# A two-layer graph network: some gathered rows of layer 0 copied from a transposed x kept in SBUF

## What was changed

The first phase also writes the transposed x into `table_t`, on ScalarE (all of the first 8 batches, half of each later one) and VectorE (the other half). From the second stretch of 16 groups on, three of the four columns of the 16th group of layer 0 are not gathered from `table0`: their 48 chunks of eight columns are copied out of `table_t`, 28 by ScalarE and 20 by VectorE, and TensorE multiplies them with `W_msg[:128]`. The counts move to a strip of 1088 elements, shifted once a batch; `sums` is cleared batch by batch; near the end of layer 0 ScalarE copies the new table from `sums` into `table_t`. The edge numbers of the columns go through DRAM in the first phase and are loaded in one DMA.

```diff
-COLS = 4
+PAD = GROUP - FIRST_N * J
+COUNTS = 2 * GROUP + WINDOW
+CLEAR = COUNTS - PAD
+COLS = (3, 4)
+OWN_FROM = (1, 0)
+KEEP = 5
+LATER = 8
...
+                    def keep_x(i, k):
+
+                        part = part_of(i, k)
+                        js = range(J) if k < LATER else range(J // 2)
+                        act.copy(nodes_of(table_t, st.item(i, k), part)[:, js.start:js.stop, :],
+                                 ps_x[k % 2][:, js.start:js.stop, 0:part]).then_inc(table_ok, 1)
...
-                    st.run(act, BATCHES, [(0, copy_x), (0, clear_sums)], beside=weights)
-                    act.wait_ge(zero_ok, BATCHES)
-                    act.dma_start(row, sums[0:1, :]).then_inc(row_in, 16)
-                    act.wait_ge(row_in, 16)
+                    act.copy(sums[:, 0:CLEAR], spread(nil[:], [P, CLEAR])).then_inc(zero_ok, 1)
+                    st.run(act, BATCHES, [(0, copy_x), (0, keep_x)], beside=weights)
...
             def is_own(k):
 
-                return own is not None and k % PACE == PACE - 1 and k < OWN_GROUPS * PACE
+                return own is not None and k % PACE == PACE - 1 and OWN_FROM[layer] * PACE <= k < OWN_GROUPS * PACE
...
-                return J - (COLS if is_own(k) else 0) - (1 if has_single(k) else 0)
+                return J - (cols if is_own(k) else 0) - (1 if has_single(k) else 0)
...
             def filler(n):
 
+                if layer == 0:
+                    return dve if n % 12 in (1, 4, 6, 9, 11) else act
                 return dve if n % 8 in (1, 4, 6) else act
...
+                if is_own(k):
+                    nth = (own_group(i, k) - OWN_FROM[layer] + 1) * cols
+                    pe.wait_ge(filled_act, nth)
+                    pe.wait_ge(filled_dve, nth)
+                for j in range(J):
+                    kept = is_own(k) and j >= J - cols
+                    last = pe.matmul(ps_p[k % 2][:, j, :], eaT[:, k % 2, j, :], wm[:, 1, :], start=True,
+                                     stop=not (head or kept))
+                    if kept:
+                        last = pe.matmul(ps_p[k % 2][:, j, :], cols_t[:, j - (J - cols), :], wm[:, 0, :], start=False, stop=True)
...
+                whole = J - cols if is_own(k) else J
+                if whole < J:
+                    dve.tensor_tensor(msg[:, k % 4, whole:J, :], ps_p[k % 2][:, whole:J, :],
+                                      spread(bcv[:, BM:BM + 1, :], [P, J - whole, D]), ALU.add)
+                dve.tensor_tensor(msg[:, k % 4, 0:whole, :], ps_p[k % 2][:, 0:whole, :], rows[:, 0:whole, :], ALU.add
+                                  ).then_inc(add_ok, 1)
...
-                    to = row[:, bass.ds(first, WINDOW)]
+                    to = row[:, bass.ds(first, WINDOW)] if counts is None else counts[:, bass.ds(place, WINDOW)]
...
+                    stages["act"] = stages["act"] + [(0, lambda i, k: fill(act, i, k))]
+                    stages["dve"] = stages["dve"][:2] + [(0, lambda i, k: fill(dve, i, k))] + stages["dve"][2:]
...
+            def move_counts(i, k):
...
+                dve.tensor_copy(to, taken).then_inc(c["cr"], 1)
+                dve.wait_ge(c["cr"], st.done(i, k))
+                dve.tensor_copy(counts[:, 0:GROUP], counts[:, GROUP:2 * GROUP]).then_inc(c["moved"], 1)
+                dve.wait_ge(c["moved"], st.item(i, k) * 3 + 2)
+                dve.tensor_copy(counts[:, GROUP:GROUP + WINDOW], counts[:, 2 * GROUP:COUNTS]).then_inc(c["moved"], 1)
+                dve.wait_ge(c["moved"], st.item(i, k) * 3 + 3)
+                dve.memset(counts[:, GROUP + WINDOW:COUNTS], 0.0).then_inc(c["moved"], 1)
...
+            def keep_table(n):
...
+                        act.copy(table_t[:, lo:hi], sums[:, lo:hi])
```

More of the change, by code:

```diff
@@ L55 @@
 HEAD = SLOTS
-ZERO = 512
-COLS = 4
+PAD = GROUP - FIRST_N * J
[5 more added lines that the diff above has]
+LATER = 8
 BUFS = 2
@@ L282, in build @@
             first_in, first_f, first_t, first_ok = sem("first_in"), sem("first_f"), sem("first_t"), sem("first_ok")
-            head_in, row_in = [sem(f"head_in{g}") for g in range(HEAD)], sem("row_in")
+            head_in, numbers_out, table_ok, table_half, sorted_ok = [sem(f"head_in{g}") for g in range(HEAD)], sem("numbers_out"), sem("table_ok"), sem("table_half"), sem("sorted_ok")
             x_in = [sem(f"x_in{s}") for s in range(8)]
@@ L375, in copy_x @@
                         st.reuse(act, x_m, i, k, 2)
+                        st.reuse(act, table_half, i, k, 2)
                         act.wait_ge(x_t, st.done(i, k))
                         act.copy(xT[:, k % 2, :, 0:part], ps_x[k % 2][:, :, 0:part]).then_inc(x_c, 1)
[L379 to L384, removed]
+                    def keep_x(i, k):
[3 more added lines that the diff above has]
+                                 ps_x[k % 2][:, js.start:js.stop, 0:part]).then_inc(table_ok, 1)
                     def weights(t):
@@ L391, in weights @@
                             act.copy(idf[0:QROWS[-1], 1, whole, :], ids[0:QROWS[-1], 1, whole, :]).then_inc(srcf_ok, 1)
+                        if t == 5:
+                            act.wait_ge(idf_ok, 2)
+                            act.wait_ge(first_in, 16)
+                            act.copy(ids[:, 0, 0:whole, :].rearrange("g q (j p) -> g q j p", j=J),
+                                     ids[:, 1, 0:whole, :].rearrange("g q (p j) -> g q j p", j=J)).then_inc(sorted_ok, 1)
                         for to, what in late[2 * (t - 2):2 * (t - 1)] if t >= 2 else []:
@@ L396, in _ @@
                     act.wait_ge(const_ok, 10)
-                    st.run(act, BATCHES, [(0, copy_x), (0, clear_sums)], beside=weights)
-                    act.wait_ge(zero_ok, BATCHES)
-                    act.dma_start(row, sums[0:1, :]).then_inc(row_in, 16)
-                    act.wait_ge(row_in, 16)
+                    act.copy(sums[:, 0:CLEAR], spread(nil[:], [P, CLEAR])).then_inc(zero_ok, 1)
+                    st.run(act, BATCHES, [(0, copy_x), (0, keep_x)], beside=weights)
+                    act.wait_ge(sorted_ok, 1)
+                    per = P // PACE
+                    for q in range(whole):
+                        to = numbers_dram[1:1 + J, q * per * P:(q + 1) * per * P].rearrange("j (m r) -> m j r", r=P)
+                        act.dma_start(to, ids[PACE - 1::PACE, 0, q, :].rearrange("m (j r) -> m j r", j=J)
+                                      ).then_inc(numbers_out, 16)
+                        to = numbers_dram[0, q * per * P:(q + 1) * per * P].rearrange("(m r) -> m r", r=P)
+                        act.dma_start(to, ids[PACE - 1 - SHIFT::PACE, 0, q, 0:P]).then_inc(numbers_out, 16)
+                    act.wait_ge(zero_ok, 1)
+                    act.wait_ge(table_ok, BATCHES)
+                    act.wait_ge(numbers_out, 16 * 2 * whole)
                 @block.tensor
@@ L497, in _, with keep_x @@
                     dve.wait_ge(early_in, 32)
+                    def keep_x(i, k):
+                        if k < LATER:
+                            dve.sem_inc(table_half, 1)
+                            return
+                        part = part_of(i, k)
+                        dve.wait_ge(x_c, st.done(i, k))
+                        dve.tensor_copy(nodes_of(table_t, st.item(i, k), part)[:, J // 2:J, :],
+                                        xT[:, k % 2, J // 2:J, 0:part]).then_inc(table_half, 1)
                     def table_rows(i, k):
@@ L549, in build, with edge_stages @@
             sem.join()
-        def edge_stages(layer, ph, sem, se, win_at, own=None, by_sp=False, raw_bank=None):
+        def edge_stages(layer, ph, sem, se, win_at, own=None, by_sp=False, raw_bank=None, counts=None):
             L = sem.name
@@ L579, in edge_stages @@
             if own is not None:
-                cols_t = sb(L + "cols_t", [P, BUFS, P], F32, ph)
-                filled_act, filled_dve, col_t = sem("filled_act"), sem("filled_dve"), sem("col_t")
+                cols = COLS[layer]
+                bufs = cols if layer == 0 else BUFS
+                cols_t = sb(L + "cols_t", [P, bufs, P], F32, ph)
+                filled_act, filled_dve = sem("filled_act"), sem("filled_dve")
+                col_t = sem("col_t") if layer == 1 else None
                 turn_fill_act, turn_fill_dve = sem("turn_fill_act"), sem("turn_fill_dve")
             def is_own(k):
-                return own is not None and k % PACE == PACE - 1 and k < OWN_GROUPS * PACE
+                return own is not None and k % PACE == PACE - 1 and OWN_FROM[layer] * PACE <= k < OWN_GROUPS * PACE
             if by_sp:
@@ L681, in filler, with load_numbers @@
             def filler(n):
+                if layer == 0:
+                    return dve if n % 12 in (1, 4, 6, 9, 11) else act
                 return dve if n % 8 in (1, 4, 6) else act
             def complete(k):
[L687 to L700, removed]
+                return next((c for c in range(cols) if (CHUNKS * (c + 1) - 1) // cols == k % PACE), None)
```

(114 more changed lines are left out.)

75 lines of the change are left out of this document (44 added, 31 removed).

## The program it belongs to

```python
# layer 0
msg = relu(concat([x[src], edge_attr], -1) @ W_msg + b_msg)          # one row per edge
summed = segment_sum(msg, dst); counts = segment_sum(ones, dst)
h = concat([x, summed / maximum(counts, 1)], -1) @ W_upd + b_upd
x1 = layernorm(x + relu(layer_norm(h) * gamma + beta + x))
# layer 1
u = gelu(layer_norm(x1, ln1_g, ln1_b)) @ W_conv
agg = segment_sum(u[src] * dinv[src] * dinv[dst], dst)               # self loops included
f = gelu(gelu(layer_norm(x1 + agg + b_conv, ln2_g, ln2_b) @ W1 + b1) @ W2 + b2)
out = layernorm(x1 + x1 + f)
```

## The kernel as it stood

| | |
|---|---|
| time, median of 3 | 3858.12 us (3857.32 to 3860.95) |
| the profiled execution | 3853.94 us, span 3852.1 us |
| GpSimd busy | 2821.1 us (73%) |
| TensorE busy | 2515.0 us (65%), granted clock 0.70 on average |
| VectorE busy | 1952.1 us (51%) |
| ScalarE busy | 1843.3 us (48%) |
| indirect gathers | 2954, 944 ns each |
| column copies in layer 1 | 7680 on ScalarE, 4608 on VectorE |

### One profiled run, no edit

How to read it: one execution, slowest core, us unless ns; L and a number is a source line. 1 busy time by engine, 2 the same in 40 slices (tenths; PEclk the granted TensorE clock), 3 DMA queues, 4 the chain that set the end, 5 groups by cost and what they waited for, 6 DMA issues and landing times. The chain is left out here.

```text
span 3852.1 us, 104652 instructions
## 1 busy us (share of the span) xinstructions
PE 2515.0 (65%) x15343; PEld 2247.4 (58%) x15343; DVE 1952.1 (51%) x9758; ACT 1843.3 (48%) x10096; POOL 2821.1 (73%) x2995
## 2 busy tenths in 40 slices
PE   6877777777777776777655556556566556655655
PEld 5867766666666666666554445545555445444544
DVE  4555445444454445444364555555555555555552
ACT  3433333333334333333245556566666665665662
POOL 4777777777777777777747777777777777777774
PEclk9987778788788888787775556556555655655656
DMA  8444434444444444444742222222222222222221
GB/s 203 126 120 119 122 114 117 117 122 116 114 115 119 120 114 117 119 119 116 101 83 56 65 61 61 64 64 61 64 64 62 64 64 61 61 67 61 61 66 42
DMA packets 207463, 354.60 MB, mean 92 GB/s; under 512 B 78311, under 2 KB 86258, under 8 KB 206829
## 3 DMA queue, kind: packets, MB, share of 16 engines
q0 software_dynamic: 95552, 195.88, 20.0%
q10 hardware_dynamic: 58838, 104.87, 9.7%
q1 hardware_dynamic: 52438, 48.44, 5.1%
HBM read 323.28 MB, written 25.60 MB: 91 GB/s over the span
## 5 line engine op out<-in xcount | busy, mean ns | idle before, releaser
L656 POOL DMA_INDIRECT got<-table,both_idx x2954 | 2788.2, 944 | 975.9 <-issue 863.0
L823 PE MATMUL both_window<-both_hot,got 128*128 128x64 f32 x3128 | 692.4, 398 | 722.3 <-issue 415.9
L823 PEld LDWEIGHTS both_window<-both_hot,got 128*128 128x128 f32 x3128 | 646.3, 306 | 790.0 <-issue 506.0
L752 ACT COPY both_cols_t<-table_t 128x1 f32 x7680 | 814.2, 187 | 477.9 <-issue 477.2
L752 DVE COPY both_cols_t<-table_t 128x1 f32 x4608 | 553.9, 154 | 403.7 <-issue 401.9
L847 DVE TENSOR_TENSOR both_msg<-both_ps_p,got 128x512 f32<-128x512 f32 x383 | 264.1, 690 | 861.6 <-DMA got<-table,both_idx 656.4
L785 ACT ACTIVATE both_msg<-both_msg 128x512 f32<-128x512 f32 x391 | 246.1, 629 | 929.7 <-DVE both_msg L847 919.1
L823 PE MATMUL both_window<-both_hot,both_msg 128*128 128x64 f32 x3128 | 468.8, 300 | 288.9 <-DVE both_hot L834 152.3
L823 PEld LDWEIGHTS both_window<-both_hot,both_msg 128*128 128x128 f32 x3128 | 445.8, 220 | 322.4 <-DVE both_hot L834 164.3
L801 PE MATMUL both_ps_p<-wm,both_eaT 128*128 128x128 f32 x3128 | 506.5, 314 | 0.0
L801 PEld LDWEIGHTS both_ps_p<-wm,both_eaT 128*128 128x128 f32 x3128 | 473.8, 231 | 0.0
(11 more groups left out here) (149 smaller groups left out, 2118.8 us busy)
## 6 DMA issues: line engine op xcount, KB each, us to landing
both_ea<-in_edge_attr ACTq DMA_DIRECT2D x390, 256.0 KB
both_single<-table SPq DMA_DIRECT2D x5888, 0.5 KB
got<-table,both_idx POOLq DMA_INDIRECT x2954
xb<-in_x SPq DMA_DIRECT2D x24, 256.0 KB, 8.1
table<-shared SPq DMA_DIRECT2D x24, 256.0 KB, 5.3
both_xb<-in_x SPq DMA_DIRECT2D x24, 256.0 KB
x_dram<-both_x SPq DMA_DIRECT2D x24, 256.0 KB
table<-both_u SPq DMA_DIRECT2D x24, 256.0 KB
```

The costliest lines, as they stand in the source:

```text
L656: pool.indirect_dma_start(out=got[:, s, j, :], out_offset=None, in_=table, in_offset=bass.IndirectOffsetOnAxis(ap=idx[:, s, j:j + 1], axis ...
L752: copied = act.copy(to, row_of) if eng is act else dve.tensor_copy(to, row_of)
L823: last = pe.matmul(win_sum[k % 2], rows, hot[:, k % 4, j, :], start=(j == 0), stop=(j == J - 1))
```

## Expected

GpSimd's gathers were taken to bound layer 0, then VectorE and GpSimd together at about 77.3 us a period. A gain of 30 us, with 7 us lost at the ends, gave 3835 us, range 3790 to 3885 us.

## On the chip

Run time went up by 5.5%.

The changed kernel takes 4071.99 us (median of 4, 4071.18 to 4073.75) against 3857.72 us before: ratio 1.0554, 95% interval 1.0537 to 1.0571. It is 214 us slower.

The account below looks back on a forecast made before the run.

Parts of the forecast that it names:

- GpSimd was the bound before, and 69 gathers are worth 86 us: Layer 0: GpSimd's gathers bind at 1.248 us each; 69 left out save 86 us if GpSimd stays the bound.
- The sum of VectorE's row, 76 us a period: VectorE, layer 0: 36.6 us busy, 33 for 20 chunks, about 2.5 for the count strip, 16 gaps of 0.2: 76 us.
- from the row of one engine to the period: Layer 0: VectorE and GpSimd share the bound at about 77.3 us a period, 1.3 us times 23 gained, 30 us.
- The rival: Layer 0: no gap hides, VectorE and ScalarE obstruct each other; VectorE's period 80 us, time near 3895 us; slower: chance 0.28.
- The 7 us at the ends: First phase and end of layer 0: extra copies, waits and the copy of sums into the table lose 7 us.

## Looking back

### Why the prediction was wrong

The prediction was 3835 us, a gain; the kernel took 4071.99 us against 3857.72 before, 214 us longer.

**The main cause.** The change put 48 register loads into every 16 groups of layer 0, 28 on ScalarE's queue (0.55 us each) and 20 on VectorE's (0.60), and the engine gets no new work while its queue is in one: behind the copies VectorE stood idle for 0.7 us ahead of 164 of 181 window additions. With 42 of the 48 loads dropped and every copy kept, still addressed by registers, the kernel took 3759.79 us (0.9765 of before); with all of them it takes 4071.99 (1.0554). With the copies left out altogether it took 3756.3. So the copying itself costs nothing that counts here, the loads more than 300 us.

**GpSimd was the bound before, and 69 gathers are worth 86 us: right as a mechanism.** Without the copies the gain was 91 us, with the copies and few loads or none 91 to 95 us, on medians of about 3850. But the gain exists only as long as GpSimd stays the bound. In the changed kernel GpSimd had slack, and with the 69 gathers issued again beside all the copies the time was 4071.17 us, unchanged.

**The sum of VectorE's row, 76 us a period: nearly right.** That row was VectorE's work, 20 chunks of copies with their gaps and a gap ahead of each window addition. The trace gives 57.1 us busy and 20.7 us of issue, 77.8. It was near by luck: the gap ahead of a window addition was put at 0.2 us, from layer 1, whose copies stand behind that addition and whose load has one number. Behind the copies of layer 0, with two numbers, it was 0.7 us ahead of 164 of 181 additions, 10 us a period in place of 3.2. The 3 us that VectorE idles at the turn of the loop were left out. The chunks were cheaper, 1.23 us each in place of 1.65, 8 us a period less, since part of their loads did hide.

**The step that failed: from the row of one engine to the period.** The prediction let the period (16 groups) be 77.3 us, shared by VectorE and GpSimd, as if what hid of the gaps paid for the hand-overs between engines. It was 88.4. Over its own 78 us VectorE waited 8.4 us for TensorE. ScalarE, with 51.3 us busy and 13.4 of issue, waited 15.4 us a period for VectorE's additions (174.2 us in the window), and its index copies (the edge numbers that each gather needs), which come in the same order, then held GpSimd up for 15 us. Each group passes ScalarE, TensorE, VectorE and ScalarE again, and an engine that is late in one step hands the delay on. With ScalarE's copies left out VectorE's busy time and issue came to 73 us, less than GpSimd's 75, and the period was still 82.9. Over the kernel without copies ScalarE's chunks alone cost 49 us, VectorE's alone 169, both 315. The fullest row, set against GpSimd's 75, gives nothing for either alone, and 2.8 us a period, some 64 us, for both.

**What these runs leave open.** How the 8 to 13 us a period over GpSimd's 75 split among the single waits was not separated. TensorE's granted clock in 500 to 1500 us was 0.77 in the changed kernel and 0.82 before and without copies, and its busy time a period rose from 56.9 us without copies to 62.2, so part of the 97 us that both sets of copies cost over the sum of each alone may come from it. It is not what decides: with VectorE's copies alone the clock was 0.81, with the window addition moved ahead of the copies 0.80, and both were slower than before. The wait of TensorE for the copied columns (2.9 us a period) is not it either, as one of 2.2 us is there in the kernel whose copies read fixed columns without loads, which took 3757.73 us.

**The rival was named and priced too low.** The prediction's case for a slower kernel was that no gap hides and that the steps of VectorE and ScalarE stand in each other's way. The second half happened, the first only in part. But it was given VectorE's row alone, 80 us a period and 3895 us. A case in which two engines hinder each other must carry their waits in its price, not the row of one of them. A load ahead of each of 36 steps in 80 us, on an engine that would hardly ever wait, was reason enough for a wider range.

**The 7 us at the ends: not seen.** With no column copies in layer 0, but the longer first phase, the strip and the copy of the table all present, the kernel was 91 us under before, more than the 86 of the 69 gathers.

**Why two loads don't hide behind one chunk of copies.** The Trainium skill, Perfetto Trace Analysis, "DVE / Act Engine Instruction", says that the sequencer pushes an engine's instruction into a wait queue and goes on to the next one, while by "Sequencer-only Instruction" it is ready for the next only when its own has been executed. The trace agrees: the chunk's load of 0.60 us leaves 0.23 us of idle behind the split message addition (0.55 and 0.28 us); then the copies go out as the queue reaches them, and behind them the window addition's load of 0.54 us leaves 0.7 to 0.8 us of idle. With the chunk's load dropped and its eight copies kept, at 0.56 us, the window addition's load, 0.53 us there, left issue ahead of 73 of 213 window additions, against 164 of 181. Advanced Engine Details and Errata of the Trainium skill, "Engine Queue Depths", gives these two engines a queue of 8; no run here shows the depth. By that figure, as an estimate, a full queue of copies at the measured 0.07 us covers 0.56 us, enough for one such load and not for the two. Putting the window addition ahead of the copies didn't help (4157.51 us): the chunk's load then stood behind additions of 0.23 and 0.20 us, with 14.7 us of idle a period ahead of the chunks in place of 5.8, and the waits for TensorE grew from 8.4 to 10.7 us.

### What to carry to other kernels

Before work is moved to an engine that looks half idle, count the register loads in its queue: here each took 0.3 to 0.6 us, and they show in no busy share, only as "issue". They stayed hidden while the engine had a long instruction or a wait ahead of it, and stood bare behind short instructions. Where engines hand each group on in turn, expect waits between them on top of the fullest row. Here VectorE's busy time and issue came to 59 us a period with few loads and cost nothing beside GpSimd's 75; at 73 us the period was 8 us over GpSimd's, at 78 us 13. And try the plan first with the suspected cost taken out (fixed addresses, loads held): one run, at 3757.73 us beside 4071.99, showed both the gain to be had and what took it.

### What the runs showed of the hardware that was not expected

- Register loads took 0.304 us for one number, 0.539 for two and 0.598 for eight on VectorE's queue, 0.549 for eight on ScalarE's and 0.69 for eight on SyncE's. So the step from one number to two was 0.235 us, and the one from two to eight 0.06. The loads read different tiles and no run varied the count alone.
- A 128x1 copy on VectorE reads 143 to 154 ns in the groups in every run, so its mean hides whether it waits for its queue. Its pace shows it: 0.12 us from copy to copy right behind a register load, 0.07 where the queue is ahead.
- Where the loop of 16 groups turns, VectorE and ScalarE show about 3 us of issue (2.97 and 3.15 us in two of the turns). Before the change VectorE showed at most 0.4 us ahead of the same instruction, and it waited 380 us in the 1000 for gathered rows.
- The copies with their loads cost 49 us on ScalarE alone and 169 us on VectorE alone, and 315 us together.
